# Row maxima turned by VectorE's block transpose instead of a matmul, and a rearranged front, in an eight-core attention and mixture kernel

**Trace summary.** The page is one execution under the profiler, slowest core; times in us unless marked ns, Lnnn a source line. Parts: engine busy times, 40 slices in busy tenths (PEclk is TensorE's granted clock), DMA queues, the critical chain, the costliest instruction groups (busy, mean ns, idle before and its releaser), DMA issues.

```text
span 132.8 us, 3730 instructions; the slowest of 8 cores (131.9 to 132.8 us)
## 1 busy us (share of the span) xinstructions
PE 127.4 (96%) x1478; PEld 108.8 (82%) x1478; DVE 87.5 (66%) x195; ACT 79.4 (60%) x167; POOL 55.7 (42%) x74
## 2 busy tenths in 40 slices
PE   6988999998999999999999999999999999999992
PEld 3245958887888988888898898789998999999992
DVE  5615995989678748685597598775823456576432
ACT  3266455877759597786495566584664890348200
POOL 5228979978976915999910020004000002400000
PEclk9999999999999999999999999999999999999999
DMA  3894588999993599700999589991000000000000
GB/s 97 181 275 78 111 193 184 204 233 228 240 229 87 121 203 224 155 2 5 193 215 213 132 231 264 283 391 56 5 0 5 0 0 0 7 17 0 0 5 17
DMA packets 5278, 16.88 MB, mean 127 GB/s; under 512 B 1198, under 2 KB 2398, under 8 KB 5248
## 3 DMA queue, kind: packets, MB, share of 16 engines
q1 hardware_dynamic: 4972, 16.36, 52.1%
q10 hardware_dynamic: 288, 0.27, 0.7%
HBM read 7.15 MB, written 0.11 MB: 55 GB/s over the span
## 4 chain that ended last, share of the span: by engine, by line
PE 89%; DMA 3%; DVE 3%; ACT 1%; SPq 1%; issue 1%
PE prep_ps L1029 16%; PE scores_ps L1085 16%; PE pv_ps L1098 15%; PE prep_ps L1184 11%; PE prep_ps L1168 6%; PE scores_ps L1168 6%; PE misc_ps L1049 5%; DMA ctx_gelu<-ctxT_dram 3%; PE scores_ps L1049 2%; PE misc_ps L1038 2%; PE pv_ps L1002 2%; DVE part_max L744 1%; PE pv_ps L1049 1%; PE scores_ps L1002 1%; PE misc_ps L1008 1%; PE misc_ps L1011 1%
## 5 line engine op out<-in xcount | busy, mean ns | idle before, releaser
L744 DVE TENSOR_REDUCE part_max<-prep_ps 128x1 f32<-128x500 f32 x84 | 52.5, 672 | 13.7 <-PE prep_ps L1029 13.2
L693 ACT ACTIVATE prob_all<-scores_ps 125x448 f32<-125x448 f32 x96 | 46.4, 552 | 14.8 <-PE scores_ps L1085 14.4
L1029 PE MATMUL prep_ps<-key_h,q_h 128*128 128x500 f32 x84 | 35.5, 432 | 0.9 <-DVE part_max L744 0.5
L1085 PE MATMUL scores_ps<-q_quad,keys 100*125 100x224 f32 x192 | 36.3, 280 | 0.0
L1085 PEld LDWEIGHTS scores_ps<-q_quad,keys 100*125 100x125 f32 x192 | 32.7, 187 | 3.9 <-issue 0.5
L1098 PE MATMUL pv_ps<-prob_all,val_gelu 125*17 125x112 f32 x768 | 21.5, 260 | 0.0
L1029 PEld LDWEIGHTS prep_ps<-key_h,q_h 128*128 128x128 f32 x84 | 15.7, 190 | 4.8 <-issue 2.2
L1098 PEld LDWEIGHTS pv_ps<-prob_all,val_gelu 125*17 125x17 f32 x768 | 17.5, 97 | 1.8
L539 POOL TENSOR_TENSOR key_l<-key_full,key_h 128x500 fp32r<-128x500 f32 x12 | 15.0, 1257 | 3.3 <-ACT key_full L631 2.6
L476 POOL TENSOR_TENSOR var_eps<-mean_var,ln_eps_c 112x1 f32<-112x1 f32 (+1 forms) x3 | 0.6, 192 | 33.6 <-DVE mean_var L734 33.6
L527 POOL TENSOR_TENSOR key_h<-key_full,zero 128x500 fp32r<-128x500 f32 x9 | 9.2, 1019 | 3.0 <-ACT key_full L631 2.9
(11 more groups left out here) (120 smaller groups left out, 164.9 us busy)
## 6 DMA issues: line engine op xcount, KB each, us to landing
keys<-key_h SPq DMA_DIRECT2D x28, 187.5 KB, 4.3
w<-W_dram SPq DMA_DIRECT2D x8, 512.0 KB, 11.1
keys<-key_l SPq DMA_DIRECT2D x14, 187.5 KB, 4.3
ctx_gelu<-ctxT_dram SPq DMA_DIRECT2D x3, 562.5 KB, 7.1
ctx_gelu<-ctxT_dram SPq DMA_DIRECT2D x3, 187.5 KB, 4.7
keys<-key_h SPq DMA_DIRECT2D x4, 125.0 KB, 2.4
keys<-key_h SPq DMA_DIRECT2D x4, 62.5 KB, 3.6
keys<-key_l SPq DMA_DIRECT2D x2, 125.0 KB, 2.5
```

What stands on the lines that cost most here:

```text
L693: nc.scalar.activation(prob_of(u), scores_ps[0:KP, u % BANKS, 0:HALF], ACT.Exp, scale=SCALE).then_inc(exp_done, 1)
L744: nc.vector.reduce_max(part_max[:, m, g:g + 1], max_bank(b, i)[:, 0:CK], AX_X).then_inc(max_reduced, 1)
L1029: mm(max_bank(b, i)[:, 0:CK], q_h[b % 2][:].rearrange("p h q -> p (h q)")[:, m * P:(m + 1) * P], key_h[b % 2][:, GT * g:GT * g + GT], star ...
L1085: last = mm(scores_ps[0:KP, u % BANKS, (g % 2) * QN:(g % 2 + 1) * QN], keys[0:KS, b % 2, g, t], q_quad[b % 2][0:KS, g], start=True, stop=True)
```

**Old kernel.**

- time, three runs: 134.83 us median (134.82 to 135.99)
- span of the profiled execution, slowest core: 132.8 us (cores 131.9 to 132.8)
- granted TensorE clock, every core: 0.999 to 1.000
- TensorE busy: 127.4 us (96%)
- VectorE busy: 87.5 us (66%)
- ScalarE busy: 79.4 us (60%)
- GpSimd busy: 55.7 us (42%)
- chain that ended last, by engine: TensorE 89%, DMA 3%, VectorE 3%

**Computes.**

```python
x = x + tanh(g_xattn) * attn(layernorm(x), ctx, ctx)   # 32 x 56 tokens of 128; ctx 32 x 1500 x 96
x = x + tanh(g_ffn) * moe(layernorm(x))

def attn(query, key, value):          # 16 heads of 8
    q, k, v = query @ Wq + bq, key @ Wk + bk, value @ Wv + bv
    p = softmax(q @ k.T * 8 ** -0.5)  # over the 1500 keys, per head
    return (p @ v) @ Wo + bo

def moe(x):                           # 8 experts of 512, the top 2 of the softmaxed gates
    g = top2_normalised(softmax(x @ Wg + bg))
    return sum_e g_e * (gelu(x @ W1_e + b1_e) @ W2_e + b2_e)
```

**Modification.** The row jobs and the identity made for them are gone. VectorE now writes the negated maxima to every 33rd column of `neg_max` (the rest stays zero), turns that tile with its transpose of 32x32 blocks, and copies four pieces of four partitions into `q_quad`. All of it comes right after the last maximum of each half. In the front, VectorE instead of ScalarE copies the transposed x; the query is spread over three heads first and five after; the rows of ones of the context are set by memsets on VectorE and GpSimd and no longer loaded by two DMAs; the first key ones move from VectorE to GpSimd, ahead of its root; the copies of key ones are issued later. The front's order of value and maximum jobs changes where the row job was.

```diff
     FRONT = [("key", 0, 2), ("max", 0, 0), ("select",), ("max", 0, 1), ("max", 0, 2), ("value", 0, 0),
              ("max", 0, 3), ("max", 0, 4), ("value", 0, 1), ("max", 0, 5), ("max", 0, 6), ("value", 0, 2),
              ("max", 0, 7), ("max", 0, 8), ("key", 1, 0), ("max", 0, 9), ("max", 0, 10), ("key", 1, 1),
-             ("max", 0, 11), ("key", 1, 2), ("max", 0, 12), ("value", 1, 0), ("value", 1, 1), ("row", 0, 0),
-             ("max", 0, 13), ("value", 1, 2), ("max", 0, 14)]
+             ("max", 0, 11), ("key", 1, 2), ("max", 0, 12), ("value", 1, 0), ("max", 0, 13), ("value", 1, 1),
+             ("max", 0, 14), ("value", 1, 2)]
     FRONT_BANKS = {("key", 0, 0): "pv", ("key", 0, 1): "second", ("key", 0, 2): "third", ("value", 0, 0): "misc",
                    ("value", 0, 1): "pv", ("value", 0, 2): "third", ("key", 1, 0): "first",
                    ("key", 1, 1): "second", ("key", 1, 2): "pv", ("value", 1, 0): "first",
-                   ("value", 1, 1): "second", ("row", 0, 0): "misc", ("value", 1, 2): "pv"}
+                   ("value", 1, 1): "second", ("value", 1, 2): "pv"}
     FRONT_MAXES = 15
 
     NEXT = tuple(range(5, 17)) + (17, 18, 19, 21, 22, 23)
     MAX_STEPS = {0: (0, 1, 2, 3, 4, 5) + tuple(range(6, 20)) + (21, 22, 23), 1: (0, 1, 2, 3) + NEXT,
                  2: (0, 1, 2) + NEXT, 3: (0, 1, 2)}
-    ROW_STEPS = {(0, 1): (0, 8), (1, 0): (0, 20), (1, 1): (1, 6), (2, 0): (1, 20), (2, 1): (2, 6),
-                 (3, 0): (2, 20), (3, 1): (3, 6)}
     KEY_STEPS = {0: (11, 14, 18), 1: (9, 13, 17)}
     VALUE_STEPS = {1: (2, 5, 24), 2: (11, 15, 24)}
     ACC_STEP, HEADS_STEP, PROJECT_STEP, TOKENS_STEP = 3, 8, 12, 23
...
             "p (g k r) -> p g k r", g=QUADS, k=5)
         part_max = sb("part_max", [P, MT, NG])
         key_full = sb("key_full", [P, NG, CK])
-        neg_max = sb("neg_max", [P, 2, MH + P], F32R)
-        ident_r = sb("ident_r", [P, P], F32R)
+        neg_max = sb("neg_max", [P, 2, MH * (TB + 1)])
+        turned = sb("turned", [P, 2, MH, TB])
         val_gelu = sb("val_gelu", [P, NE * GW])
         val_all = val_gelu[:, 0:2 * KT * PAIRS * VC].rearrange("p (k t a d) -> p k t a d", k=2, t=KT, a=PAIRS)
         val = [val_all[0:KP, k] for k in range(2)]
...
         later_loaded = sem("later_loaded")
         ctx_loaded = [sem(f"ctx_loaded{k}") for k in range(2)]
         ctx_part = [sem(f"ctx_part{g}") for g in range(NG)]
-        ctx_ones_loaded = sem("ctx_ones_loaded")
+        ctx_ones_ready = sem("ctx_ones_ready")
         w1_loaded = sem("w1_loaded")
         w2_loaded = sem("w2_loaded")
         k_copied = [[sem(f"k{k}_half{n}_copied") for n in range(2)] for k in range(2)]
...
                 sp.dma_start(ctxT[b % 2][0:KD], ctxT_in[b][0:KD].rearrange("c (t p) -> c t p", p=KP)
                              ).then_inc(ctx_loaded[b % 2], 16)
 
-            def load_ctx_ones(k):
-
-                sp.dma_start(ctxT[k][KD:CR], ctxT_in[k][KD:CR].rearrange("c (t p) -> c t p", p=KP)
-                             ).then_inc(ctx_ones_loaded, 16)
-
             def copy_key_rows(b, g, tiles, copied):
 
                 for n, part in enumerate((key_h[b % 2], key_l[b % 2], key_h[b % 2])):
...
                 sp.dma_start(ctxT[0][0:KD, GT * g:GT * g + GT],
                              ctxT_in[0][0:KD, g * CK:(g + 1) * CK].rearrange("c (t p) -> c t p", p=KP)
                              ).then_inc(ctx_part[g], 16)
-                if g == 0:
-                    for k in range(2):
-                        load_ctx_ones(k)
             sp.dma_start(later[:], later_in).then_inc(later_loaded, 16)
             load_ctx(1)
-
-            sp.wait_ge(first_ones_ready, 2)
-            for k, first in ((0, 2), (1, 0), (1, 2)):
-                sp.dma_start(keys[SR:KS, k, first:first + 2].bitcast(F32), keys[SR:KS, 0, 0:2].bitcast(F32)
-                             ).then_inc(ones_copied, 16)
 
             for g, tiles in ((0, slice(0, GT)), (NG - 1, slice(GT, KT))):
                 sp.wait_ge(k_l_ready, g + 1)
                 for quad in range(QUADS // 2):
                     copy_key_rows(0, quad, tiles, k_part_copied[g > 0])
             load_ctx(2)
+            sp.wait_ge(first_ones_ready, 2)
+            for k, first in ((0, 2), (1, 0), (1, 2)):
+                sp.dma_start(keys[SR:KS, k, first:first + 2].bitcast(F32), keys[SR:KS, 0, 0:2].bitcast(F32)
+                             ).then_inc(ones_copied, 16)
             for quad in range(QUADS // 2, QUADS):
                 copy_key_rows(0, quad, slice(0, KT), k_copied[0][1])
 
...
                                         in0=ctxT[b % 2][:, GT * g:GT * g + GT].rearrange("c t p -> c (t p)"),
                                         in1=ctx_h[:, i % 2].bitcast(F32), op=ALU.subtract).then_inc(ctx_l_ready, 1)
 
+            def ctx_ones(k):
+                nc.gpsimd.memset(ctxT[k][KD:CR], 1.0).then_inc(ctx_ones_ready, 1)
+
+            def first_key_ones(g):
+                nc.gpsimd.memset(keys[SR:KS, 0, g].bitcast(F32), 1.0).then_inc(first_ones_ready, 1)
+
             nc.gpsimd.memset(warm, 0.0).then_inc(warm_ready, 1)
             nc.gpsimd.memset(minus_half[:], -0.5).then_inc(consts_ready, 1)
             nc.gpsimd.memset(ln_eps_c[:], LN_EPS).then_inc(consts_ready, 1)
             nc.gpsimd.memset(euler[:], EULER).then_inc(consts_ready, 1)
             nc.gpsimd.memset(zero[:], 0.0).then_inc(consts_ready, 1)
             nc.gpsimd.memset(select.bitcast(F32), 0.0).then_inc(select_zeros_ready, 1)
+            pool.wait_ge(consts_ready, 4)
+            pool.wait_ge(select_zeros_ready, 1)
+            for g in range(2):
+                first_key_ones(g)
+            pool.wait_ge(first_ones_ready, 2)
+            root(0, slice(0, TILES))
             for k in range(2):
                 value_ones(k)
-            pool.wait_ge(consts_ready, 4)
-            root(0, slice(0, TILES))
+            pool.wait_ge(val_ones_ready, 2)
+            pool.wait_ge(ln_rstd[0], 1)
+            ctx_ones(1)
+            pool.wait_ge(ctx_ones_ready, 2)
             pool.wait_ge(query_w_loaded, 16)
             split_low(0, 0)
             pool.wait_ge(q_copied, 1)
...
             ident_quads = ident.rearrange("p (g a r) -> p g a r", g=QUADS, a=1)
             nc.scalar.activation(select[:, :, 0:2], ident_quads.to_broadcast([P, QUADS, 2, QR]), ACT.Copy)
             nc.scalar.activation(select[:, :, 4:5], ident_quads, ACT.Copy).then_inc(select_ready, 1)
-            nc.scalar.activation(ident_r[:], ident, ACT.Copy).then_inc(ident_r_ready, 1)
             key_job(0, 0)
-            act.wait_ge(xn_transposed, 1)
-            nc.scalar.activation(xnT[:], misc_ps[:, 0:TOK], ACT.Copy).then_inc(xnT_copied, 1)
             key_job(0, 1)
             act.wait_ge(q_copied, 1)
             nc.scalar.activation(q_round[:], q_full[:], ACT.Copy).then_inc(q_rounded, 1)
...
             def spread_maxima(b, n):
 
                 first, end = ((0, MH), (MH, MT))[n]
+                blocks = end - first
                 dve.wait_ge(max_reduced, NM * b + (FIRST_MAXES, NM)[n])
                 if b:
-                    dve.wait_ge(max_transposed, 2 * b + n - 1)
+                    dve.wait_ge(maxima_turned, 2 * b + n - 1)
                 elif n == 0:
                     dve.wait_ge(neg_zeros_ready, 1)
-                nc.vector.tensor_reduce(neg_max[:, n, 0:end - first], part_max[:, first:end], AX_X, ALU.max, negate=True
+                diagonal = neg_max[:, n, 0:blocks * (TB + 1)].rearrange("p (m j) -> p m j", j=TB + 1)[:, :, 0]
+                nc.vector.tensor_reduce(diagonal, part_max[:, first:end], AX_X, ALU.max, negate=True
                                         ).then_inc(neg_max_ready, 1)
-
-            def place_row(b, n):
-
-                first, end = ((0, MH), (MH, MT))[n]
-                dve.wait_ge(max_transposed, 2 * b + n + 1)
+                dve.wait_ge(neg_max_ready, 2 * b + n + 1)
+                if b:
+                    dve.wait_ge(rows_placed, 2 * b + n - 1)
+                nc.vector.transpose(turned[:, n, 0:blocks].rearrange("p m j -> p (m j)"),
+                                    neg_max[:, n, 0:blocks * TB]).then_inc(maxima_turned, 1)
+                dve.wait_ge(maxima_turned, 2 * b + n + 1)
                 if b >= 2:
                     dve.wait_ge(scored, units_of(b - 2))
-                nc.vector.tensor_tensor(
-                    q_quad[b % 2][SR:KS].rearrange("p g n -> p (g n)")[:, first * P:end * P]
-                    .rearrange("p (m r) -> p m r", r=P),
-                    misc_ps[0:MH, 0:(end - first) * P].rearrange("p (m r) -> p m r", r=P),
-                    ident[0:MH, 0:end - first].rearrange("p (m a) -> p m a", a=1).to_broadcast([MH, end - first, P]),
-                    ALU.mult).then_inc(rows_placed, 1)
+                place = q_quad[b % 2][SR:KS].rearrange("p g n -> p (g n)")[:, first * P:end * P].rearrange(
+                    "p (m i r) -> p m i r", i=P // TB, r=TB)
```

(58 more changed lines are left out.)

**After the run.** The kernel now needs 3.6% more time.

The changed kernel takes 140.18 us (median of 4 runs, 139.55 to 140.37) against 134.85 us: slower, ratio 1.036 (95% interval 1.031 to 1.041). The profiled span grew from 132.8 to 138.3 us.

What follows compares the result with a forecast made beforehand. TensorE was taken to bound the kernel nearly everywhere (89% of the chain that ended last). Gains of 1.7 + 0.4 + 0.5 less 0.3 us gave 2.3 us: 132.5 us, range 131.0 to 133.9 us.

Steps and rivals of the forecast that it cites:

- TensorE bounds the kernel, so eight row matmuls less save 1.7 us and some waits: TensorE's stream: four 512-wide (0.24 us) and four 384-wide (0.18 us) matmuls removed save 1.7 us, plus 0.4 us for short waits.
- A transpose and four copies cost about 0.25 us each, some 0.6 us more a half: VectorE after each half: 0.6 us more eight times, 5 us of idle time, nearly all hidden; 0.3 us off for late maxima.
- The strongest way to the other side: VectorE's block between reductions starves TensorE of banks: 4.8 us lost against 2.6 gained, 137.0 us; slower by over 1%: 0.05.
- The front gives 0.5 us: Front: x copy on VectorE brings ScalarE's rounded query some 0.35 us earlier, no wait for loaded ones; 0.5 us gained.

**Why the prediction was wrong.**

The forecast was 132.5 us (131.0 to 133.9); the kernel took 140.18 us.

**The main cause.** The change places each half's row maxima with four small VectorE copies from SBUF to SBUF, and 128-wide ones were held up while GpSimd worked: 0.22 to 0.26 us each beside an idle GpSimd, and up to 1.32 us beside its `tensor_tensor` operations. One group of four took 3.6 us at the end of the front, another 3.8 us in batch 2. Behind the first TensorE waited 1.0 us for the rows themselves; behind the second it ran out of banks for maxima and waited 2.2 us, and after that its granted clock stood at the low level for some 7 us on the slowest core and about half as long on most others. With the new rows alone, on the old front, the kernel took 140.15 us. With the same copies written as reductions over one element, and three small DMAs (copies of rows of ones into the keys) put back in their old place, it took 133.33 us.

- *TensorE bounds the kernel, so eight row matmuls less save 1.7 us and some waits.* This held as far as the total shows. The kernel with reductions and those three DMAs early is at a ratio of 0.984 (0.979 to 0.989), or 133.33 against 135.27 us: 1.9 us, where the forecast's sum was 2.3 us. The terms of that sum were not measured one by one.
- *A transpose and four copies cost about 0.25 us each, some 0.6 us more a half.* This step failed. The price was taken from a 128-wide operation of VectorE while GpSimd was idle. The transposes kept to it (0.28 to 0.31 us) and so did the median copy (0.247 us), but the mean copy took 0.408 us, and what counts is the group: 3.8 us in a piece against a forecast of 1.0 us for four. That is more than two banks of slack can hide. The forecast took VectorE's operations one by one and never asked what GpSimd does at the same time, although GpSimd's row of busy tenths stood at 9 at both places.
- *The strongest way to the other side: the block between two reductions starves TensorE at every half, 137.0 us.* The mechanism was named rightly and the chance given to it was too small. It came not at all halves but at two of the four first halves, where GpSimd was busy throughout, and there it was several times larger. At the second halves the copies are 96 wide; one group of them started beside a running GpSimd operation and was not held (1.03 us). What was left out is the clock. A mean of 0.975 over 138.3 us is a loss of at most 3.5 us, beside waits for VectorE's maxima and rows that grew from 0.5 to 4.0 us. With one slow group alone left in, a core with a fallen clock (mean 0.975) ended 1.8 us after those that kept it, 136.3 against 134.5 us.
- *The front gives 0.5 us.* This step failed too. The rounded query was to come some 0.35 us earlier. It came at 9.98 against 10.33 us on the slowest cores, but over all eight the median was 9.90 us after and 9.75 us before, so this gain is not shown. On three cores a VectorE operation of the layer norm (xn) took 1.84 us instead of 0.60 us beside a GpSimd memset. And the diff also moved three DMAs of key ones to just ahead of the second half's key rows on SyncE's queue, which the forecast didn't price. With the front alone the kernel took 137.25 us (median of 135.39 to 137.99) against 134.92 us, with the three DMAs early again 134.74 us, a ratio of 0.997 (0.993 to 1.002). In the changed kernel this cost was hidden: TensorE was so late from the slow copies that it never waited for the keys. It showed when the copies alone were written as reductions: a wait of up to 2.4 us, and 137.58 us (median of 134.87 to 138.26).

The holds fit what the Trainium skill says in "SBUF — State Buffer", section "Who interferes with whom": VectorE's `copy`, `cast` and `tensor_scalar` can, when their operands meet certain conditions, take a port pair that GpSimd needs, the one that comes second "fully blocks" until the other's whole instruction is done, and on trn2 `tensor_reduce` never contends. The traces here agree: copies of up to 1.32 us that end with GpSimd's operations, a `tensor_scalar` pair of 1.84 instead of 0.60 us beside a GpSimd memset, and 32 reductions of at most 0.285 us in the same places. That the 96-wide copies were spared fits a condition on the operands, but no run tested which.

Still open is what decides on which cores the clock falls after a wait of some 2 us: with one slow group put back, three of eight cores kept it at 1.000. These were the three whose xn had been held in the front, but in the changed kernel such cores lost the clock as well. How much the held xn costs was not tried by itself: in the fastest kernel's profiled execution the cores with it ended some 0.7 us later, while with the new front alone and the DMAs early no such difference shows.

**What to carry to other kernels.**

Price a VectorE operation together with what GpSimd does at that moment: small SBUF-to-SBUF copies can each wait for a whole GpSimd instruction, and a chain of four can wait four times; an operation of another kind that does the same work (here a reduction over one element) may not. In this kernel, bound by TensorE, a single wait of 2.2 us cost 1.8 us more on a core whose clock fell, so look at the longest single wait as well as at the sum. Compare the same step over all cores before calling it earlier or later: here the cores of one run differ by up to 1 us in the front. A change to the order of a DMA queue should be tried alone, since a larger delay elsewhere can hide what it costs.

**What the runs showed of the hardware that was not expected.**

- Four VectorE copies of 4x128 elements took 0.96 us with GpSimd idle and 3.78 us with it busy; the same four as reductions took 1.16 us beside a busy GpSimd.
- After a wait of 2.2 us TensorE's granted clock was at 0.50 for some 7 us, though TensorE was at work again. It happened on all eight cores of the changed kernel, for 3.5 to 7 us, and on five of eight with one slow group put back.
- The issue of one key-row copy on SyncE's queue took 0.59 us at 18.65 us and 1.84 us at 21.25 us (each on core 6 of its run), so three small copies ahead of the others, 2.30 us by themselves, moved the first of them by 2.3 us and the second by 3.7 us (a shift of 0.8 us that came from the front is taken off).
